# A two-layer graph kernel: joint softmax steps, another order of TensorE's blocks, and probabilities split before they are turned, by DMA

## The chip, the cores and the metric

One Trainium2 chip, of which the kernel uses one core. The metric is the time on the device in microseconds (us), lower is better. A core has TensorE (PE; its weight loads are shown apart, as PEld), VectorE (DVE), ScalarE (ACT), GpSimd (POOL) and SyncE (SP), which here only issues DMAs.

## The reference

The input x has 128 graphs of 64 nodes with 384 features, adj has a 64 x 64 matrix of weights for each graph. Two layers run one after the other, each with a residual:

```python
h = jnp.maximum(_layernorm(x, axis=-1), 0.0)
x = x + _L0_gnn_ref(h, adj, Wq, bq, Wk, bk, Wv, bv, beta)
h = jnp.maximum(_layernorm(x, axis=-1), 0.0)
x = x + _L1_gnn_ref(h, adj, Wl, bl, Ws, bs, Wr, br, ln_w, ln_b)
```

Layer 0 is attention with 12 heads of 32 features; an edge weight above 0 adds beta times the weight to the score, any other entry masks it:

```python
scores = jnp.einsum('bhqd,bhkd->bhqk', q, k) / jnp.sqrt(HD)
scores = jnp.where(adj_e > 0, scores + beta * adj_e, -9e15)
out = jnp.einsum('bhqk,bhkd->bhqd', jax.nn.softmax(scores, axis=-1), v)
```

Layer 1 runs this round twice, with its own weights each time:

```python
a = jax.nn.softmax(jnp.einsum('bid,bjd->bij', h, h) / temper, axis=-1)
delta = a * adjacency_matrix
attn = delta / (jnp.sum(delta, axis=-1, keepdims=True) + 1e-10)
ctx = einsum(attn * upper, h @ wl.T + b_l) + diag(attn)[..., None] * (h @ ws.T + b_s) + einsum(attn * lower, h @ wr.T + b_r)
h = jax.nn.relu(layernorm(ctx) * g + beta)
```

## The kernel before, in words

The work comes in 32 units of 4 graphs, so 256 nodes, which are two tiles (t) of 128 partitions with two graphs each. Three stages of different units run in each pass of the loop: A, the attention of unit i; E, the first round of layer 1 for unit i - 1; F, its second round for unit i - 2. The last steps on the output of unit i - 3 are done in the same pass. The first four and the last five passes are written out, the others are a hardware loop; all have the same order.

Precision: each f32 operand is split into an f16 high half and an f16 low half (the rest), and a product is the sum of three f16 products. So nearly every value has a step for its high half (ScalarE) and one for its low half (VectorE or GpSimd).

The order on each engine is written out by hand, in one body function for each, and engines wait for each other by counted semaphores. TensorE's order is the list FILLS: each entry is one fill of one of the eight PSUM banks, taken in turn, and wait_bank makes TensorE wait until the fill that had the bank before has been read. The blocks of a pass, in order, with the lines of the profile:

- QK (L379), three fills: q and k of unit i. ScalarE writes the high halves (L637), VectorE the low ones (L990). SyncE then copies q into the block-structured qx (L319, four DMAs), once q_lo has counted 3 and q_hi 3.
- TE, TF (L371): the normed features of E and F turned, f32 against the identity. TE's halves are written by ScalarE (L584) and VectorE (L902); TF's by ScalarE (L665, L667) and GpSimd (L809).
- V (L389), two fills. High half ScalarE (L672), low half VectorE (L1028).
- UE, UF (L406): the similarities of E and F, each 36 products with 64 columns, in a bank of its own. VectorE takes the maximum (L910, L913), ScalarE the exponential (L604), GpSimd multiplies with the adjacency split in three sides (L785, L775), VectorE sums and inverts (L919 to L931), ScalarE scales (L616) and VectorE writes the low half (L937): a chain that is run once for E and once for F.
- S (L474), four fills: the scores, 72 products against qx, so with the queries of two heads on partitions. VectorE scales and adds the mask (L975) and takes the maximum (L981), GpSimd subtracts it (L800), ScalarE takes the exponential in place (L629).
- DF, fills 0 to 2 (L419 twice, L389): weights of the second round on tile 0. The first two fills are the upper and lower side of one graph each, written in two halves of 64 partitions, the third is the node itself. VectorE adds the bias (L958), ScalarE writes the high half (L594), GpSimd the low half (L793).
- AF (L440): F's attention turned, f16, then copied by ScalarE (L624); DF, fills 3 to 5.
- P (L485), four fills: the f32 probabilities turned, 12 products. ScalarE copies them to px_hi (L703, eight steps of 64 partitions), VectorE writes px_lo (L1071, eight steps). px holds zeros where the keys of one graph meet the queries of the other.
- TA (L371): the normed features of unit i + 1 turned, halves by ScalarE (L712, L713) and GpSimd (L840).
- DE fills 0 to 2, CF (L455, F's context), AE, DE fills 3 to 5.
- O (L496), two fills: the probabilities times v, 72 products of 33 columns on the full array. VectorE divides by the sum (L1089, L1091), GpSimd adds x_res (L855).
- CE (L455): E's context. VectorE adds the node's own part (L967).

A norm is statistics on VectorE (L885, L889, and small steps on it up to L894), a power and a product on GpSimd (L761, L766) and the application on ScalarE (L577). After O, VectorE does both output steps, add_same of E, norm 1 (of the new x) and norm E; at the head of the next pass it does QK's fills 0 and 1, the two pairs of steps on c_F of the output (L1003, L1008), QK's fill 2, then TE.

SyncE's queue in a pass: the four qx copies; the store of a finished unit; x_old from x_mid, x_mid from x_res (copies inside the chip); x_res, adj_F, adj_E, adj for the scores; x_ln of the unit after next.

## Time and profile before

| | |
|---|---|
| median of three runs | 1489.94 us (1484.57 to 1521.57) |
| the profiled execution, its own time | 1484.57 us |
| its span, first to last instruction | 1482.8 us |
| mean granted TensorE clock | 0.961 of full |

The profile is one execution. Its page lists the busy time of each engine, the chain of waits and the groups of instructions by line and form; the trace behind it gives the instructions in order of time (the timeline) and the busy time, granted clock and DMA share of any stretch (the windows). In a row of the timeline the columns are start, length, engine, line, operation, what is written from what, and the count of merged instructions; in square brackets stand the idle time before it and what ended it. A row of a PE instruction begins before the last one has ended, since the matmuls are pipelined.

### The profile page before, as it was taken

Reading aid. Unit: us, or ns where it says so; the run is one execution under the profiler, and the core shown is the slowest. Engines: PE = TensorE matmul, PEld = TensorE weight load, DVE = VectorE, ACT = ScalarE, POOL = GpSimd, SP = SyncE. Lnnn points to the kernel's source line nnn. Section 1 sums busy time; section 2 is a strip of 40 time slices with the busy share of each in tenths; the row PEclk is TensorE's granted clock in tenths of the full one; section 3 lists DMA queues with packets and bytes.
Section 4 is the critical chain, followed back from the end, with each engine's and each line's share of the span. In section 5 each row is a group of like instructions: output and inputs, shape, how many; then the busy total and the mean of one; then the engine's idle time right before and its main releaser. Section 6 shows DMA issues by size and latency. Waiting matters only on the chain. (4 is left out here: it accounts for less than half of the span.)

```text
span 1482.8 us, 46745 instructions
## 1 busy us (share of the span) xinstructions
PE 1303.3 (88%) x16960; PEld 931.3 (63%) x16960; DVE 1284.5 (87%) x3133; ACT 806.3 (54%) x1884; POOL 861.1 (58%) x1079
## 2 busy tenths in 40 slices
PE   3799998889898889998889998888998888998885
PEld 2667666666666666666666666666666666666653
DVE  5778989988988888988889988888889989888865
ACT  4655555545555645555645655655655655654532
POOL 3556565566565666566656556656556556556553
PEclk9799999999999999999999999999999999999988
DMA  7211112222112222112222112222112222111200
GB/s 229 65 52 58 38 60 71 71 60 66 29 57 71 71 60 68 36 49 71 71 60 67 42 44 69 71 60 71 42 39 71 71 60 71 43 45 57 58 35 33
DMA packets 175463, 91.13 MB, mean 61 GB/s; under 512 B 138560, under 2 KB 167104, under 8 KB 175424
## 3 DMA queue, kind: packets, MB, share of 16 engines
q1 hardware_dynamic: 175424, 90.61, 21.1%
q8 instruction: 25, 0.41, 0.1%
q14 instruction: 14, 0.11, 0.0%
HBM read 40.25 MB, written 12.58 MB: 36 GB/s over the span
## 5 line engine op out<-in xcount | busy, mean ns | idle before, releaser
L793 POOL TENSOR_TENSOR d_half<-d_full,d_half 128x384 f16<-128x384 f32 x256 | 230.0, 919 | 172.2 <-ACT d_half L594 168.9
L594 ACT CAST d_half<-d_full 128x384 f16<-128x384 f32 x256 | 125.0, 512 | 207.1 <-DVE d_full L958 201.7
L419 PE MATMUL bank<-w_hi,hT_F 128*64 128x384 f16 x1536 | 223.3, 362 | 0.0
L419 PE MATMUL bank<-w_hi,hT_E 128*64 128x384 f16 x1536 | 199.9, 329 | 0.0
L379 PE MATMUL bank<-hT_A,w_hi 128*128 128x256 f16 x1152 | 193.0, 275 | 0.0
L809 POOL TENSOR_TENSOR hT_F<-hT_full,hT_F 128x256 f16<-128x256 f32 x96 | 91.9, 967 | 126.9 <-ACT hT_F L667 126.8
L379 PE MATMUL bank<-hT_A,w_lo 128*128 128x256 f16 x576 | 158.6, 275 | 6.2 <-POOL hT_A L840 6.2
L629 ACT ACTIVATE s<-s 128x768 f32<-128x768 f32 x64 | 53.9, 843 | 189.1 <-POOL s L800 189.1
L1071 DVE TENSOR_TENSOR px_lo<-bank,px_hi 64x384 f16<-64x384 f32 x256 | 141.9, 554 | 8.1 <-ACT px_hi L703 1.1
L800 POOL TENSOR_TENSOR s<-s,s_max 128x768 f32<-128x768 f32 x64 | 95.2, 1488 | 82.7 <-DVE s_max L981 82.7
L958 DVE TENSOR_TENSOR d_full<-bank,bias_rows 128x384 f32<-128x384 f32 x256 | 131.8, 553 | 10.2 <-PE bank L419 7.4
L419 PE MATMUL bank<-w_lo,hT_F 128*64 128x384 f16 x768 | 140.1, 361 | 0.0
L419 PEld LDWEIGHTS bank<-w_hi,hT_F 128*64 128x64 f16 x1536 | 96.4, 122 | 52.7 <-issue 2.4
L419 PE MATMUL bank<-w_lo,hT_E 128*64 128x384 f16 x768 | 126.7, 327 | 0.0
L703 ACT CAST px_hi<-bank 64x384 f16<-64x384 f32 x256 | 120.9, 472 | 7.0 <-PE bank L485 0.6
L379 PEld LDWEIGHTS bank<-hT_A,w_hi 128*128 128x128 f16 x1152 | 113.7, 99 | 13.6
L637 ACT ACTIVATE q_both<-bank,param_cols 128x256 f16<-128x256 f32 x96 | 41.4, 466 | 143.1 <-PE bank L379 143.1
L419 PEld LDWEIGHTS bank<-w_hi,hT_E 128*64 128x64 f16 x1536 | 86.9, 110 | 43.9 <-issue 5.7
L840 POOL TENSOR_TENSOR hT_A<-hT_full,hT_A 128x512 f16<-128x512 f32 x64 | 57.1, 913 | 95.0 <-ACT hT_A L713 95.0
L389 PE MATMUL bank<-w_hi,hT_F 128*128 128x384 f16 x384 | 104.7, 328 | 0.0
L389 PE MATMUL bank<-w_hi,hT_E 128*128 128x384 f16 x384 | 104.7, 328 | 0.0
L389 PE MATMUL bank<-w_hi,hT_A 128*128 128x384 f16 x384 | 98.8, 326 | 0.0
(157 smaller groups left out, 3691.8 us busy)
## 6 DMA issues: line engine op xcount, KB each, us to landing
x_ln<-x SPq DMA_DIRECT2D x32, 384.0 KB, 3.1
x_res<-x SPq DMA_DIRECT2D x32, 384.0 KB, 3.1
qx_both<-q_both SPq DMA_DIRECT2D x128, 96.0 KB, 2.3
x_mid<-x_res SPq DMA_DIRECT2D x32, 384.0 KB, 2.6
x_old<-x_mid SPq DMA_DIRECT2D x32, 384.0 KB, 2.9
out<-c_F SPq DMA_DIRECT2D x32, 384.0 KB, 2.5
adj<-adj SPq DMA_DIRECT2D x64, 64.0 KB, 2.4
adj_E<-adj SPq DMA_DIRECT2D x32, 64.0 KB, 2.6
```

Of the source, the lines that this page charges most:

```text
L379: last = nc.tensor.matmul(out_ap, wh[:, w, c, m * P:(m + 1) * P], h_[:, c, hh, node0:node0 + nodes], start=(n == 0), stop=(n == 3 * C - 1))
L389: last = nc.tensor.matmul(out_ap, h_[:, c, hh, t * P:(t + 1) * P], wh[:, w, c, :], start=(n == 0), stop=(n == 3 * C - 1))
L419: last = nc.tensor.matmul(out[side * N:(side + 1) * N, 0:D], h_[:, c, hh, at], wh[:, wround(r, which), c, :], start=(n == 0), stop=(n == 3 ...
L594: nc.scalar.copy(d_half[:, t, gr, 0, :], d_full[:, gr, :])\
L629: nc.scalar.activation(s[:, t, :, :], s[:, t, :, :], ACT.Exp).then_inc(sem["exp0"], 1)
L703: nc.scalar.copy(px[0][own, t, 2 * BP * b:2 * BP * (b + 1), g, :], ps("P", n)[own, 0:BP * P].rearrange("p (h q) -> p h q", q=N))\
L793: nc.gpsimd.tensor_tensor(d_half[:, t, gr, 1, :], d_full[:, gr, :], d_half[:, t, gr, 0, :], ALU.subtract)\
L800: nc.gpsimd.tensor_tensor(rows_of, rows_of, s_max[:, t, :].unsqueeze(2).to_broadcast([P, PAIRS * G, N]), ALU.subtract).then_inc(sem["s_sub ...
L809: nc.gpsimd.tensor_tensor(hT["F"][:, c, 1, :], hT_full[:, c, :], hT["F"][:, c, 0, :], ALU.subtract).then_inc(sem["tF_lo"], 1)
L840: nc.gpsimd.tensor_tensor(hT["A"][:, span, 1, :], hT_full[:, span, :], hT["A"][:, span, 0, :], ALU.subtract)\
L958: nc.vector.tensor_tensor(dst, ps(g, 3 * t + which)[:, 0:D], bias_rows[:, r, which // 2, :], ALU.add)\
L1071: nc.vector.tensor_tensor(px[1][at], ps("P", n)[own, 0:BP * P].rearrange("p (h q) -> p h q", q=N), px[0][at], ALU.subtract).then_inc(sem[" ...
```

## The change

1. *Joint softmax steps.* The chains of E and F become one, for the pair v = i - 1: UE and UF fill one bank U, E's tiles behind F's. The maximum, the three-sided adjacency (one DMA, one product in place of six), the weighing, the sums, the inverse and the diagonal are one instruction each over four tiles in place of two. The attention is scaled in f32 (four ScalarE steps), turned once as f32 (A, four products), and split behind the turn: high half ScalarE, low half VectorE, one step each.
2. *Order of TensorE's blocks.* QK, V, TE, TF, S, DE 0 to 2, U, DF 0 to 5, TA, A, DE 3 to 5, O, CF, CE. In FILLS four places stay empty where P's were. The bodies of the other engines follow: on VectorE the two pairs of steps on c_F stand between QK's fill 0 and 1, add_same F and norm F stand behind O; norm 0 stands behind U's maximum. d_full is doubled and d_half is one for E and one for F.
3. *Probabilities.* ScalarE takes the exponential twice, into p_nat's high half (f16) and into s (f32); GpSimd writes the low half. SyncE then turns both halves of a tile with one DMA (128 x 1536 f16), two DMAs a pass. P and the px steps go, with their zeros. O multiplies corners of 64 keys by 64 queries, 144 products of 33 columns, which alternate between the two graphs of a tile and between the tiles, so that the two banks are filled side by side; VectorE starts when both are full.
4. *Small moves.* The relu of the output goes to ScalarE and its residual to GpSimd, one step each in place of two VectorE steps; the small steps of a norm (epsilon, minus the mean) go from VectorE to GpSimd.

```diff
-    [("QK", k) for k in range(3)] + [("TE", 0), ("TE", 1)]
-    + [("TF", 0), ("TF", 1), ("V", 0), ("V", 1), ("UE", 0), ("UF", 0)] + [("S", k) for k in range(4)]
-    + [("DF", k) for k in range(3)] + [("AF", 0)] + [("DF", k) for k in range(3, 6)]
-    + [("P", k) for k in range(4)] + [("TA", 0), ("TA", 1)]
-    + [("DE", k) for k in range(3)] + [("CF", 0), ("CF", 1), ("AE", 0)] + [("DE", k) for k in range(3, 6)]
-    + [("O", 0), ("O", 1), ("CE", 0), ("CE", 1)]
+    [("QK", k) for k in range(3)] + [("V", 0), ("V", 1), ("TE", 0), ("TE", 1), ("TF", 0), ("TF", 1)]
+    + [("S", k) for k in range(4)] + [("DE", k) for k in range(3)] + [("U", 0)] + [("DF", k) for k in range(6)]
+    + 4 * [None] + [("TA", 0), ("TA", 1), ("A", 0)] + [("DE", k) for k in range(3, 6)]
+    + [("O", 0), ("O", 1), ("CF", 0), ("CF", 1), ("CE", 0), ("CE", 1)]
...
@@ SyncE
+                if live(i):
+                    if live(i - 1):
+                        sp.wait_ge(filled["O"], nth("O", i - 1, 1))
+                    for t in range(T):
+                        sp.wait_ge(sem["p_hi"], due("p_hi", i, t + 1))
+                        sp.wait_ge(sem["p_lo"], due("p_lo", i, t + 1))
+                        sp.nop(nofuse=True)
+                        sp.dma_start_transpose(pT[:, t, :, :, :].rearrange("p x a k -> p (x a) k"),
+                                               p_nat[:, t, :, :, :].rearrange("p x a k -> p (x a k)"))\
+                          .then_inc(sem["p_turned"], 16)
...
@@ TensorE
             def attend(i, u):
                 pe.wait_ge(sem["v_lo"], due("v_lo", u))
-                for t in range(T):
-                    wait_bank(pe, i, "O", t)
-                    pe.wait_ge(sem["p_lo"], due("p_lo", u, 4 * (t + 1)))
+                wait_bank(pe, i, "O", 0)
+                wait_bank(pe, i, "O", 1)
+                pe.wait_ge(sem["p_turned"], due("p_turned", u))
+                pe.nop(nofuse=True)
+                for first in range(2):
                     for h in range(H):
                         for n, (ph, vh) in enumerate(((1, 0), (0, 1), (0, 0))):
-                            last = nc.tensor.matmul(ps("O", t)[:, h * VC:(h + 1) * VC],
-                                                    px[ph][:, t, h, :, :].rearrange("p g q -> p (g q)"),
-                                                    v_half[vh][:, t, h, :], start=(n == 0), stop=(n == 2))
+                            for g in range(G):
+                                t = (first + g) % 2
+                                own = slice(g * N, (g + 1) * N)
+                                last = nc.tensor.matmul(ps("O", t)[own, h * VC:(h + 1) * VC],
+                                                        pT[own, t, ph, h // 2, (h % 2) * N:(h % 2 + 1) * N],
+                                                        v_half[vh][own, t, h, :], start=(n == 0), stop=(n == 2))
...
@@ ScalarE, body
+                if live(uO):
+                    act.wait_ge(sem["yb"], due("yb", uO))
+                    nc.scalar.activation(c_s["F"][:, :, :], c_s["F"][:, :, :], ACT.Relu).then_inc(sem["clipped"], 1)
...
+                nc.scalar.activation(p_nat[:, t, 0, :, :], s[:, t, :, :], ACT.Exp).then_inc(sem["p_hi"], 1)
                 nc.scalar.activation(s[:, t, :, :], s[:, t, :, :], ACT.Exp).then_inc(sem["exp0"], 1)
...
@@ GpSimd, body
                 if live(u0):
                     subtract_max(u0, 0)
+                if live(uE):
+                    weigh_lo("E", uE, 0)
+                if live(u0):
                     subtract_max(u0, 1)
                 if live(i + 1):
                     inverse_root("0", i + 1)
+                if live(u0):
+                    probabilities_lo(u0, 0)
+                if joint_live(v):
+                    weigh_adjacency(v)
                 if live(uF):
                     weigh_lo("F", uF, 0)
+                if live(u0):
+                    probabilities_lo(u0, 1)
+                if live(uF):
                     weigh_lo("F", uF, 1)
...
@@ VectorE, body
                 if live(u0):
                     query_key_lo(u0, 0)
-                    query_key_lo(u0, 1)
                 if live(uO):
...
                 if live(u0):
-                    query_key_lo(u0, 2)
...
+                    query_key_lo(u0, 1)
...
+                    query_key_lo(u0, 2)
...
+                if live(uF):
+                    add_same("CF", "F", uF, v, 0)
                 if live(u0):
                     norm_stats("1", u0, x_res, "x1")
-                if live(uE):
+                if live(uF):
+                    norm_stats("F", uF, c_s["F"], "c_readyF")
+                if live(uE):
+                    add_same("CE", "E", uE, v, T)
                     norm_stats("E", uE, c_s["E"], "c_readyE")
```

## Rows read from the trace of the kernel before

**Rows 1.** The page: busy us, share of the span, instructions of each engine

```profile
...
PE 1303.3 (88%) x16960; PEld 931.3 (63%) x16960; DVE 1284.5 (87%) x3133; ACT 806.3 (54%) x1884; POOL 861.1 (58%) x1079
...
```

**Rows 2.** Timeline of PE, 702 to 738 us

```profile
...
702.00 0.18 PE L496 MATMUL bank<-v_hi,px_lo 128*128 128x33 f16 x1
...
703.90 1.17 PE L455 MATMUL bank<-d_half,aT_E 128*64 128x384 f16 x12
705.00 0.28 PE L379 MATMUL bank<-hT_A,w_lo 128*128 128x256 f16 x1
...
712.52 0.33 PE L389 MATMUL bank<-w_hi,hT_A 128*128 128x384 f16 x1
...
715.53 0.76 PE L406 MATMUL bank<-hT_E 128*64 128x64 f16 x36
717.82 0.76 PE L406 MATMUL bank<-hT_F 128*64 128x64 f16 x36 [1.52 <-POOL hT_F L809]
718.51 0.20 PE L474 MATMUL bank<-k_hi,qx_both 128*128 128x64 f16 x1
...
720.71 0.35 PE L419 MATMUL bank<-w_hi,hT_F 128*64 128x384 f16 x2
...
727.84 0.59 PE L440 MATMUL bank<-ident_h,a_pack_F 128*128 128x128 f16 x4 [2.44 <-DVE a_pack_F L937]
...
734.25 1.47 PE L485 MATMUL bank<-ident,s 128*128 128x128 f32 x12
...
736.30 0.35 PE L419 MATMUL bank<-w_hi,hT_E 128*64 128x384 f16 x2
...
```

**Rows 3.** Windows: us, busy of PE, PEld, DVE, ACT, POOL, clock, DMA, GB/s

```profile
...
726.00:728.00 2.00, 0.16 (x2) 0.19 (x3) 2.00 (x3) 0.42 (x1) 1.51 (x1) 0.94 0.29 66
728.00:730.00 2.00, 2.00 (x16) 1.10 (x16) 1.92 (x9) 0.68 (x2) 0.69 (x1) 0.50 0.00 0
730.00:732.00 2.00, 2.00 (x20) 1.24 (x18) 1.85 (x5) 2.00 (x5) 1.86 (x3) 0.71 0.00 0
...
```

**Rows 4.** Timeline of SP: first qx copies of units 3 and 31

```profile
...
134.26 2.74 SPq L319 DMA_DIRECT2D qx_both<-q_both  x4
...
1376.69 2.75 SPq L319 DMA_DIRECT2D qx_both<-q_both  x4
...
```

**Rows 5.** Timeline of DVE, 704 to 712 us

```profile
...
704.28 0.56 DVE L1091 TENSOR_TENSOR hT_full<-bank,o_rsum 128x384 f32<-128x384 f32 x1
704.75 1.13 DVE L967 SCALAR_TENSOR_TENSOR c_E<-c_E,diag_E,bank 128x384 f32<-128x384 f32 x2
705.80 1.01 DVE L885 BATCH_NORM_STATS2 stats<-x_res 128x6 f32<-128x384 f32 x2
...
709.14 0.88 DVE L990 SCALAR_TENSOR_TENSOR q_both<-bank,param_cols,q_both 128x256 f16<-128x256 f32 x2 [0.29 <-issue]
...
711.38 1.14 DVE L1003 SCALAR_TENSOR_TENSOR c_F<-c_F,mv_F,param_rows 128x384 f32<-128x384 f32 x2
...
```

**Rows 6.** Timeline of SP, qx copies, and their time to landing

```profile
...
711.20 2.78 SPq L319 DMA_DIRECT2D qx_both<-q_both  x4
...
DMA to landing us min/median/max: 2.3/2.3/2.4
...
```

**Rows 7.** Groups by form: busy us, mean ns of one, idle before

```profile
...
L793 POOL TENSOR_TENSOR d_half<-d_full,d_half 128x384 f16<-128x384 f32 x256 | 230.0, 919 | 172.2 <-ACT d_half L594 168.9
...
L800 POOL TENSOR_TENSOR s<-s,s_max 128x768 f32<-128x768 f32 x64 | 95.2, 1488 | 82.7 <-DVE s_max L981 82.7
...
L761 POOL TENSOR_TENSOR rstd<-ve,half_power 128x2 f32<-128x2 f32 x64 | 44.8, 701 | 89.7 <-DVE ve L891 89.5
...
```

**Rows 8.** Timeline of POOL and ACT, 721 to 725 us

```profile
...
721.17 0.99 POOL L775 TENSOR_TENSOR ea_F<-am_F,u_F 128x384 f32<-128x384 f32 x1
...
724.38 0.68 ACT L616 ACTIVATE a_pack_F<-ea_F,rden_F 128x128 f16<-128x128 f32 x2
...
```

**Rows 9.** DMA issues: size of one, median us from issue to landing

```profile
...
x_mid<-x_res SPq DMA_DIRECT2D x32, 384.0 KB, 2.6
...
```

More of the change, by code:

```diff
@@ L106 @@
[L106 to L113 removed]
+    "u_exp": 1, "d_hiE": 4, "d_hiF": 4,
@@ L513, in body @@
                         last.then_inc(filled["QK"], 1)
+                if live(u0):
+                    for t in range(T):
+                        wait_bank(pe, i, "V", t)
+                        dense(ps("V", t)[:, 0:D], WV, hT["A"], t).then_inc(filled["V"], 1)
                 if live(uE):
@@ new lines, in attention_scale @@
+            def attention_scale(v):
+                act.wait_ge(sem["ea"], due("ea", v))
+                act.wait_ge(sem["rden"], due("rden", v))
+                if joint_live(v - 1):
+                    act.wait_ge(filled["A"], nth("A", v - 1, 0))
+                for tile in joint_tiles(v):
+                    last = nc.scalar.activation(attn[:, tile, :, :], ea[:, tile, 0:2, :], ACT.Identity,
+                                                scale=rden[:, tile:tile + 1])
+                last.then_inc(sem["attn"], 1)
@@ new lines, in attention_hi @@
+            def attention_hi(v):
+                act.wait_ge(filled["A"], nth("A", v, 0))
+                if live(v - 1):
+                    if live(v - 2):
+                        act.wait_ge(filled["CF"], nth("CF", v - 2, 1))
+                    act.wait_ge(filled["CE"], nth("CE", v - 1, 1))
+                span = joint_span(v)
+                nc.scalar.copy(aT[:, 0, span, :], ps("A", 0)[:, span.start * P:span.stop * P]
+                               .rearrange("p (t i) -> p t i", i=P)).then_inc(sem["a_hi"], 1)
@@ L751, in zero_fill @@
                 for half in range(2):
-                    nc.gpsimd.memset(qx[half].rearrange("p a b c -> p (a b c)").bitcast(F32), 0.0)
-                for half in range(2):
-                    last = nc.gpsimd.memset(px[half][:, :, :, :, :].rearrange("p t h g q -> p (t h g q)").bitcast(F32),
-                                            0.0)
+                    last = nc.gpsimd.memset(qx[half].rearrange("p a b c -> p (a b c)").bitcast(F32), 0.0)
                 last.then_inc(zeroed, 1)
             def inverse_root(which, u):
+                pool.wait_ge(sem["mv" + which], due("mv" + which, u))
+                pool.nop(nofuse=True)
+                nc.gpsimd.tensor_scalar(ve[which][:, :], mv[which][:, :, 1], LN_EPS["01EF".index(which)], None, ALU.add)\
+                    .then_inc(sem["ve" + which], 1)
+                if which != "F":
+                    nc.gpsimd.tensor_scalar(neg_mean[which][:, :], mv[which][:, :, 0], -1.0, None, ALU.mult)\
+                        .then_inc(sem["neg_mean" + which], 1)
                 pool.wait_ge(sem["ve" + which], due("ve" + which, u))
@@ new lines, in side_adjacency @@
+            def side_adjacency(v):
+                pool.wait_ge(sem["adjs_in"], due("adjs_in", v))
+                if joint_live(v - 1):
+                    pool.wait_ge(sem["ea"], due("ea", v - 1))
+                span = joint_span(v)
+                tiles = span.stop - span.start
+                nc.gpsimd.tensor_tensor(am[:, span, :, :], adjs[:, span, :].unsqueeze(2).to_broadcast([P, tiles, 3, N]),
+                                        sides[:, :, :].unsqueeze(1).to_broadcast([P, tiles, 3, N]), ALU.mult)\
+                    .then_inc(sem["am"], 1)
@@ L941, in weigh_full, with attention_lo @@
+            def attention_lo(v):
+                dve.wait_ge(sem["a_hi"], due("a_hi", v))
+                span = joint_span(v)
+                nc.vector.tensor_tensor(aT[:, 1, span, :], ps("A", 0)[:, span.start * P:span.stop * P]
+                                        .rearrange("p (t i) -> p t i", i=P), aT[:, 0, span, :], ALU.subtract)\
+                    .then_inc(sem["a_lo"], 1)
             def weigh_full(g, stage_, r, u, t):
+                of = t if stage_ == "E" else 1 - t
                 for which in range(3):
@@ L971, in score_sums @@
             def score_sums(u, t):
+                if live(u - 1):
+                    dve.wait_ge(sem["p_lo"], due("p_lo", u - 1, t + 1))
                 for b in range(2):
```

492 lines of the change are left out of this document (206 added, 286 removed).

## The prediction, made before the changed kernel was run

> **What bounds the kernel now.** I read the page's busy shares first [rows 1]: TensorE 88% and VectorE 87% of the span, GpSimd 58%, ScalarE 54%. Two engines near the top say that neither alone sets the pace, so next came TensorE's timeline over one pass of the loop, from the end of attention's product (the L496 block, "O" below) to the next one [rows 2]. Back to back, the blocks there cost: CE 703.90 to 705.00, so 1.1 us, and CF the same; QK with TE and TF 705.00 to 712.52, 7.5; V 3.0 to 715.53; each similarity 0.65; the scores S 718.51 to 720.71, 2.2; three weigh fills 4.6 (720.71 to 725.40, where the idle time starts, less the overlap of two blocks); the 18 f32 turns of P and TA 734.25 to 736.30, so 0.114 each, P 1.4 and TA 0.7; O 1.9; AF and AE about 0.9. The sum is 39.6. The timeline shows two holes: 1.52 us ahead of UF (waiting for GpSimd's low half of hT_F) and 2.44 us ahead of AF (waiting for VectorE's low half of the attention). The windows after the second hole [rows 3] show the granted clock at 0.94, 0.50 and 0.71 of full over 2 us each: after 2.4 us of idling it is at the lower level, 1.2 GHz, and it is whole again before 732. The loss is 0.12 + 1.00 + 0.58 = 1.7 us. 39.6 + 1.5 + 2.4 + 1.7 = 45.2, and a pass takes about that. So the pass is TensorE's work plus two waits plus a slow clock, and 5.6 us of it are there to be won.
>
> The mean pass comes from SyncE's first qx copy of a unit [rows 4]: unit 3 at 134.26, unit 31 at 1376.69, so 28 passes in 1242.4 us, 44.37 each. The remaining 240.4 us of the 1482.8 us span are ramp and tail.
>
> **TensorE's own work after the change.** Gone: P (1.4) and AF with AE (0.9). Added: four f32 turns of A, 4 x 0.114 = 0.5. O becomes 144 products of 64x64 corners in place of 72. Its price is not in the trace; bounds: U issues 36 products of 64 columns, in pairs of column halves, in 0.76 us less one latency of 0.20, 15.5 ns each [rows 2]. If pairs of corners stream 33 columns at that pace, 144 cost 144 x 15.5 x 33/64 = 1.15 us; if each costs what one costs in today's O (1.9/72 = 26 ns), 3.8 us. I take 15.5 ns each, as the nearest row in shape: 2.2. TensorE's pass is then 2.2 (CF, CE) + 7.5 + 3.0 + 2.2 + 4 x 4.6 + 1.3 + 0.7 + 0.5 + 2.2 = 38.0 us. Without a hole that would win 6 us a pass.
>
> **VectorE loses about 9 us a pass, GpSimd gains about 5, and neither total is the bound.** VectorE gives up the eight px_lo steps, both a_pack steps, the last add of the output and half of each joint step; GpSimd takes the probabilities' low half (two steps of 128x768), the output add, and the small steps of the norms. What matters is who waits in the new order, so I walk one pass, with 0 at the end of O.
>
> **The head: scores come late.** SyncE copies q into qx once VectorE has written q_lo number 3, the first half of its second QK step. Before the change, VectorE had after O only its second output step, add_same E, the norms 1 and E and then two QK steps. Afterwards its list is: output steps twice (0.23 + 0.56 and gaps, 1.7), add_same F 1.13, norm 1 1.3 (1.01 plus the aggregates), norm F 1.3, add_same E 1.13, norm E 1.3, QK step 0.9, two pairs on c_F of 1.14 less overlap, 2.2, and half a QK step, 0.5 [rows 5]. That is 11.5 us. Then the copies: four issues last 2.78 us, so the last begins 2.1 us after the first, and lands 2.3 us after that [rows 6]: 4.5 with the hand-over. qx is there at 16.0. TensorE has by then done CF, CE, QK, V, TE, TF: 2.2 + 7.5 + 3.0 = 12.7. A hole of 3.3 us opens ahead of S. It takes the place of the two that go, and it is longer than the 2.44 us one after which the clock fell. I charge the same 1.7 us, so S ends at 16.0 + 2.2 + 1.7 = 19.9. Moving UE and UF away from before S, and V ahead of TE, costs nothing of its own: V covers the wait for the norms, and the halves of hT_E that DE needs are written while TensorE waits for S.
>
> **The middle.** DE's first three fills end at 24.5, U at 25.8, DF at 35.0, TA at 35.7. Behind U runs a chain over three engines: maximum and negation 0.6, norm 0 on VectorE (queued there next) 1.3, its root on GpSimd 1.4 (power 0.70 and three steps near 0.2), low half of probabilities 0, then the joint weighing of the adjacency, then DF's first two low halves, then low half of probabilities 1. For GpSimd's 128x768 steps: two of 0.92 for the same width in f16 out give 1.84, the subtraction of the maximum 1.49 [rows 7]; I take 1.8. The joint weighing is two of 0.99 [rows 8], 2.0. So: 26.4, 27.7, 29.1, 30.9, 32.9, 34.7, 36.5. From the end of that weighing to ScalarE's scaling it takes today 722.16 to 724.38, 2.2 us [rows 8]; four scalings at 0.34 make 1.4: the attention is ready at 36.5, and A, due at 35.7, waits 0.8. A ends at 37.0, DE's last three fills at 41.6, O at 43.8.
>
> **The transfer that turns the probabilities.** Each moves 384 KB. The second is issued at 36.5, and O needs it at 41.6: 5.1 us of cover. No row shows a transfer that turns. The plain copy of 384 KB inside the chip lands in 2.6 us [rows 9]; the four qx copies, 384 KB together in runs of 128 bytes, take 4.4 us from the first issue to the last landing. Upper end: twice that, 8.8, as a guess for the turning of 2-byte elements. I take 4.5 to 5, hidden. The first one has 5.4 us ahead of the second. SyncE queues nothing urgent behind them: the next x_ln load, and the next qx copies 20 us later.
>
> The Trainium skill ("Advanced Engine Details and Errata", "X-Bar Transpose (TRN2)") says that transposing DMAs on this chip are as fast as regular ones. By it the transfer would land in the 2.6 us of the copy and the sum would be the same; no row can show it.
>
> ScalarE loses 4 us of px_hi and gains a second exponential per half and the output's relu; at 54% busy it is late only where the walk names it. GpSimd's list behind the last low half (DF's second pair 1.8, x_res 1.9, hT_A 1.8, DE's second pair 1.8) ends near 44, when CE needs it at 44.9: about 1 us of cover, so any GpSimd step that is slower than I take it shows in the pass.
>
> **The sum.** A pass of 43.8 us against 44.37: 28 x 43.8 = 1226.4, plus 240.4 of ramp and tail left as they are (short passes, bound by latencies that shorten in one place and lengthen in another), plus 1.8 us between span and time of the profiled execution (1484.57 and 1482.8): 1468.6. The profiled execution is the fastest of the three and 5 us under their median of 1489.94. Forecast 1469 us, 1.4% under the median; about 2% is what a measurement of this kernel can tell from no change.
>
> **Rivals.**
> 1. *The clock holds.* The hole of 3.3 us falls so that the clock doesn't drop, or drops inside the hole. For it: the 1.52 us hole cost no clock. Against: the 2.44 us one did, and this one is longer. 43.8 - 1.7 = 42.1; 28 x 42.1 + 242.2 = 1421. Chance 0.22. The mirror of it, a cheaper O at 1.15 us, gives 29 us and is in its range.
> 2. *The transfer is late (slower).* One mechanism: p_lo of the second half is the last of GpSimd's chain, and the turning takes longer than 5.1 us. From 5.7 us on the change loses. At 8 us each pass is 2.9 longer: 1469 + 81 = 1550. For it: small runs, and a queue that only moves plain rows in this trace. Against: 4.4 us for the small-run copies. Chance 0.24.
> 3. *VectorE is not late.* If the list after O were done by the time TensorE reaches S, only A's 0.8 would be left: 38.8 a pass, 28 x 38.8 + 242.2 = 1329. Against it stand durations that are all measured. Chance 0.05.
> 4. *Small products have a floor.* At 25 ns for each of 144, O takes 3.6, 1.4 more: 28 x 1.4 = 39, 1508. Today's O runs at 26 ns with 33 columns, whose streaming would be half of that, so something other than columns sets it; but U's 15.5 ns speaks against a floor for products that alternate between parts of the array. Chance 0.11. The Trainium skill ("TensorE: Matmul & The Clock Gate", "Wait — 56ns, not 53.3ns?") has this rule: start-to-start never drops below about 25 ns, however small N is. By U's row the trace disagrees for pairs.
>
> The forecast has 0.38. Faster by over 2% (under 1460): rivals 1 and 3 and a third of the forecast's own spread, 0.39. Within 2%: 0.34. Slower (over 1520): most of rival 2 and a little of the rest, 0.27. The forecast's own range is 1440 to 1500. For 8 in 10 I go from 1400, the clock held and O cheap (1421 less 20), to 1560, rival 2 a little past its 1550. Rival 3 and the far end of the transfer are left out.
>
> **What would show it.** Right: the chain of waits has TensorE (or its weight loads) ahead of the scores waiting for the qx copies, some 3 us in each of 28 passes, and no wait ahead of UF; the clock is low over the scores; VectorE's busy share falls to near 70% and GpSimd's rises above 70%. The turning transfers land in under 5 us and nothing at the O block waits for them. Wrong: a wait of O for the transfer (rival 2); no wait ahead of S (rival 3); a block of O near 3.6 us (rival 4); a mean clock above 0.98 (rival 1).

## The result and the profile after

The changed kernel takes 1524.75 us (median of 12 runs, 1522.94 to 1527.54). Run beside it, the kernel before took 1505.82 us (12 runs, 1484.57 to 1523.13). The ratio is 1.0246, 95% interval 1.0229 to 1.0262: slower. The kernel before has two levels, six of its 12 runs at 1484.57 to 1493.46 us and six at 1518.17 to 1523.13, and the ratio is taken to the lower one; against the upper level the changed kernel is within 0.5%. In the three later groups of runs its medians were 1521.58, 1494.69 and 1488.45 us. So an edit of the changed kernel is read below against 1525 us, and the ratio to the kernel before is given beside it. The changed kernel itself was not run again in those groups; its 12 runs lie within 0.3%.

The page of the changed kernel: span, busy us, share and instructions; the chain that ended last; a part of the DMA issues:

```profile
span 1525.0 us, 49158 instructions
...
PE 1290.4 (85%) x18752; PEld 933.9 (61%) x18752; DVE 991.2 (65%) x2149; ACT 736.9 (48%) x1693; POOL 1009.0 (66%) x1207
...
PE 40%; DVE 28%; issue 13%; POOL 6%; DMA 6%; SPq 5%; DVEq 1%; ACT 1%; POOLq 1%; ACTq 0%
...
pT<-p_nat SPq DMA_TRANSPOSE x64, 3.7
```

Against [rows 1] VectorE is 293 us lighter and GpSimd 148 us heavier, and TensorE is 13 us lighter. None of that reached the time, and TensorE's waits say why (engine, line, what it waited for: us in total, times, longest):

```profile
PE bank L480 <- DMA qx_both<-q_both: 115.7, 32, 4.7
PE bank L383 <- DVE d_full L984: 45.5, 29, 2.2
PE bank L383 <- ACT x_ln L585: 27.6, 3, 10.9
PE bank L383 <- ACT c_E L585: 10.0, 2, 7.2
...
PE bank L499 <- DMA pT<-p_nat: 3.5, 1, 3.5
```

Two waits recur in each pass: scores (L480) for the qx copies, 3.8 us, which was forecast, and the turn TA (L383) for VectorE's reading of a bank (L984), 1.6 to 1.8 us, which was not. O (L499) waits for the turned probabilities once in the whole run.

TensorE's timeline of one pass of the changed kernel, the first row of each block of interest:

```profile
723.63 1.17 PE L461 MATMUL bank<-d_half_F,aT 128*64 128x384 f16 x12
...
725.70 0.28 PE L391 MATMUL bank<-hT_A,w_lo 128*128 128x256 f16 x1
...
739.85 0.23 PE L480 MATMUL bank<-k_hi,qx_both 128*128 128x64 f16 x1 [3.84 <-DMA qx_both<-q_both]
...
748.00 0.76 PE L416 MATMUL bank<-hT_E 128*64 128x64 f16 x36
...
758.27 0.60 PE L383 MATMUL bank<-ident,x_ln 128*128 128x128 f32 x4
760.65 0.44 PE L383 MATMUL bank<-ident,x_ln 128*128 128x128 f32 x2 [1.78 <-DVE d_full L984]
761.12 0.66 PE L446 MATMUL bank<-ident,attn 128*128 128x128 f32 x4
761.70 0.35 PE L429 MATMUL bank<-w_hi,hT_E 128*64 128x384 f16 x2
...
766.32 0.20 PE L499 MATMUL bank<-v_hi,pT 64*64 64x33 f16 x2
...
768.71 0.52 PE L461 MATMUL bank<-d_half_F,aT 128*64 128x384 f16 x4
```

With 0 at the end of O (723.63), as in the prediction, the reader can lay the two beside each other: QK at 2.1 (2.2 forecast), scores at 16.2 (16.0), U at 24.4 (24.5), TA at 34.6 (35.0), A at 37.5 (36.5), the last DE fills at 38.1 (37.0), O at 42.7 (41.6), the end of O at 45.1 (43.8). The windows over the scores (us, busy of PE, PEld, DVE, ACT, POOL, clock, DMA, GB/s) answer to [rows 3]:

```profile
738.00:740.00 2.00, 0.15 (x4) 0.16 (x5) 1.53 (x4) 2.00 (x6) 2.00 (x3) 0.85 0.93 232
740.00:742.00 2.00, 2.00 (x41) 2.00 (x40) 0.57 (x2) 0.50 (x2) 1.24 (x2) 0.50 0.65 255
742.00:744.00 2.00, 2.00 (x43) 1.80 (x42) 1.97 (x4) 0.00 (x0) 0.39 (x1) 0.79 0.48 195
```

The clock loss is 0.30 + 1.00 + 0.42 = 1.7 us, as charged. Such a loss, called a low below, doesn't come once in every pass. Windows over whole passes, two of the changed kernel and then two of the kernel before:

```profile
690.10:735.10 45.00, 39.64 (x589) 28.94 (x588) 30.35 (x67) 22.55 (x53) 31.17 (x37) 0.96 0.30 76
780.20:826.30 46.10, 40.73 (x590) 29.51 (x588) 30.41 (x67) 22.73 (x53) 31.17 (x37) 0.93 0.30 74
```

```profile
666.20:711.20 45.00, 40.94 (x532) 29.15 (x531) 40.08 (x98) 24.88 (x59) 26.65 (x33) 0.96 0.20 58
756.20:799.50 43.30, 39.24 (x532) 28.37 (x531) 38.80 (x98) 24.70 (x59) 26.71 (x33) 1.00 0.21 61
```

Windows of 1 us over the last 28 passes of each give the count. The kernel before has 17 lows, one in each of 17 passes of 45 us, and none in 11 passes of 43.3; it loses 29 us by them. The changed kernel has 36: one in each of 20 passes, most of them of 45.0 to 45.1 us, and two in each of 8 passes, of 45.7 to 46.2; it loses 61 us.

What happened ahead of TA is on three engines at once. VectorE, then ScalarE, GpSimd and SyncE over the same stretch of the changed kernel:

```profile
756.81 0.95 DVE L943 TENSOR_REDUCE side_sum<-ea 128x12 f32<-128x768 f32 x1 [2.29 <-POOL ea L786]
757.79 0.17 DVE L946 TENSOR_REDUCE easum<-side_sum 128x4 f32<-128x12 f32 x1
758.06 0.47 DVE L949 SCALAR_TENSOR_TENSOR den<-esum,easum 128x4 f32<-128x4 f32 x1
758.57 0.18 DVE L952 RECIPROCAL rden<-den 128x4 f32<-128x4 f32 x1
758.78 1.35 DVE L954 TENSOR_TENSOR diag<-side_sum,rden 128x4 f32<-128x4 f32 x1
760.05 1.01 DVE L984 TENSOR_TENSOR d_full<-bank,bias_rows 128x384 f32<-128x384 f32 x2
```

```profile
758.83 1.28 ACT L625 ACTIVATE attn<-ea,rden 128x128 f32<-128x128 f32 x4 [3.48 <-issue]
```

```profile
754.96 1.81 POOL L786 TENSOR_TENSOR ea<-am,u_s 128x768 f32<-128x768 f32 x1
756.73 1.78 POOL L806 TENSOR_TENSOR d_half_F<-d_full,d_half_F 128x384 f16<-128x384 f32 x2
758.47 1.64 POOL L821 TENSOR_TENSOR p_nat<-s,p_nat 128x768 f16<-128x768 f32 x1
```

```profile
755.07 6.53 SPq L364 DMA_TRANSPOSE pT<-p_nat  x2
```

VectorE idles 2.3 us for GpSimd's weighing of the adjacency, and does its sums; the one on four elements per partition (diag, L954) takes 1.35 us and ends as GpSimd's step beside it ends (758.78 + 1.35 = 760.13; 758.47 + 1.64 = 760.11). Only then does it read DF's fill 3, whose bank TA's second fill wants. The attention itself was ready at 758.83 + 1.28 = 760.11, 36.5 on the walk.

SyncE's first qx copies of units 3 and 31 [rows 4 for the kernel before]:

```profile
146.06 2.75 SPq L322 DMA_DIRECT2D qx_both<-q_both  x4
...
1413.34 2.73 SPq L322 DMA_DIRECT2D qx_both<-q_both  x4
```

That is 1267.3 us for 28 passes, 45.26 each (44.37 before, 43.8 forecast), and 1525.0 - 1267.3 = 257.7 us for ramp and tail (240.4 before). Of the 42 us by which the span grew, 25 lie in the passes and 17 in ramp and tail.

### The profile page after: what moved, and what is told of

It is laid out like the page before. It is cut to its first block, busy times and chain, and to the rows that moved or that the text cites. A ratio compares the mean times of both kernels' runs of the same rounds, so it can differ in the third digit from the quotient of the medians.

```text
span 1525.0 us, 49158 instructions
## 1 busy us (share of the span) xinstructions
PE 1290.4 (85%) x18752; PEld 933.9 (61%) x18752; DVE 991.2 (65%) x2149; ACT 736.9 (48%) x1693; POOL 1009.0 (66%) x1207
## 4 chain that ended last, share of the span: by engine, by line
PE 40%; DVE 28%; issue 13%; POOL 6%; DMA 6%; SPq 5%; DVEq 1%; ACT 1%; POOLq 1%; ACTq 0%
PE bank L429 15%; PE bank L480 7%; PE bank L401 7%; PE bank L499 5%; DMA qx_both<-q_both 5%; SPq L322 4%; DVE stats L913 4%; POOL ea L786 4%; PE bank L416 3%; DVE c_F L993 2%; DVE c_E L993 2%; DVE q_both L1018 2%; DVE stats_F L913 2%; DVE stats_E L913 2%; DVE side_sum L943 2%
## 5 line engine op out<-in xcount | busy, mean ns | idle before, releaser
L480 PE MATMUL bank<-k_hi,qx_both 128*128 128x64 f16 x1536 | 115.2, 230 | 115.7 <-DMA qx_both<-q_both 115.7
L429 PE MATMUL bank<-w_hi,hT_F 128*64 128x384 f16 x1536 | 200.5, 329 | 0.0
L480 PEld LDWEIGHTS bank<-k_hi,qx_both 128*128 128x128 f16 x1536 | 110.8, 123 | 123.3 <-issue 110.3
L984 DVE TENSOR_TENSOR d_full<-bank,bias_rows 128x384 f32<-128x384 f32 x256 | 138.9, 553 | 69.3 <-PE bank L429 64.7
L806 POOL TENSOR_TENSOR d_half_E<-d_full,d_half_E 128x384 f16<-128x384 f32 x128 | 115.3, 914 | 86.0 <-ACT d_half_E L603 86.0
L644 ACT ACTIVATE p_nat<-s 128x768 f16<-128x768 f32 x64 | 54.0, 843 | 222.6 <-POOL s L813 222.6
L653 ACT ACTIVATE q_both<-bank,param_cols 128x256 f16<-128x256 f32 x96 | 41.4, 465 | 218.1 <-PE bank L391 218.1
L806 POOL TENSOR_TENSOR d_half_F<-d_full,d_half_F 128x384 f16<-128x384 f32 x128 | 114.4, 914 | 42.1 <-ACT d_half_F L603 42.1
L429 PE MATMUL bank<-w_lo,hT_F 128*64 128x384 f16 x768 | 127.5, 328 | 0.0
L429 PEld LDWEIGHTS bank<-w_hi,hT_F 128*64 128x64 f16 x1536 | 87.9, 111 | 45.4 <-issue 10.1
L480 PE MATMUL bank<-k_lo,qx_both 128*128 128x64 f16 x768 | 112.5, 230 | 0.0
L829 POOL TENSOR_TENSOR c_F<-c_F,x_old 128x768 f32<-128x768 f32 x32 | 57.6, 1801 | 79.3 <-ACT c_F L668 79.3
L821 POOL TENSOR_TENSOR p_nat<-s,p_nat 128x768 f16<-128x768 f32 x64 | 105.1, 1643 | 1.9 <-ACT s L645 1.9
```

The source lines that it names most:

```text
L429: last = nc.tensor.matmul(out[side * N:(side + 1) * N, 0:D], h_[:, c, hh, at], wh[:, wround(r, which), c, :], start=(n == 0), stop=(n == 3 ...
L480: last = nc.tensor.matmul(dst, qx[qh][:, c * UG + graph, slot:slot + 2, :].rearrange("p h q -> p (h q)"), k_half[kh][:, c, graph * N:(grap ...
L806: nc.gpsimd.tensor_tensor(d_half[stage_][:, t, gr, 1, :], d_full[:, of, gr, :], d_half[stage_][:, t, gr, 0, :], ALU.subtract)\
L821: nc.gpsimd.tensor_tensor(p_nat[:, t, 1, :, :], s[:, t, :, :], p_nat[:, t, 0, :, :], ALU.subtract)\
L984: nc.vector.tensor_tensor(dst, ps(g, 3 * t + which)[:, 0:D], bias_rows[:, r, which // 2, :], ALU.add)\
```

## The experiments

"The run with ..." stands below for the changed kernel with that edit. The numbers of all of them, before each is told (pass: mean of the last 28, from the qx copies; clock: granted, over the profiled run):

| run | median us (lowest to highest, runs) | ratio to before, 95% | pass us | clock |
|---|---|---|---|---|
| second QK step first | 1496.21 (1495.93 to 1496.89, 4) | 0.9836 (0.9814 to 0.9858) | 44.2 | 0.933 |
| filler products | 1501.89 (1501.05 to 1503.98, 4) | 0.9876 (0.9853 to 0.9900) | 44.4 | 0.975 |
| other banks | 1496.10 (1493.57 to 1498.77, 10) | 1.0042 (1.0018 to 1.0066) | 44.3 | 0.938 |
| other banks, weighing earlier | 1474.99 (1472.69 to 1476.00, 4) | 0.9690 (0.9667 to 0.9713) | 43.6 | 0.926 |
| all three | 1413.82 (1413.11 to 1415.49, 4) | 0.9294 (0.9272 to 0.9316) | 41.6 | 0.961 |
| and clip later | 1411.22 (1409.30 to 1413.11, 4) | 0.9436 (0.9396 to 0.9475) | 41.4 | 0.963 |
| and adjacency later | 1366.28 (1363.48 to 1368.91, 4) | 0.9177 (0.9134 to 0.9219) | 39.9 | 0.978 |
| norm steps back | 1535.37 (1534.72 to 1536.72, 4) | 1.0262 (1.0220 to 1.0305) | 45.7 | 0.933 |
| before, c_F pairs moved | 1485.60 (1482.80 to 1487.07, 7) | 0.9935 (0.9910 to 0.9961) | 44.4 | 0.960 |
| before, probabilities alone | 1524.45 (1520.62 to 1526.27, 4) | 1.0183 (1.0137 to 1.0228) | 45.5 | 0.938 |

The kernel before that belongs to each ratio had 1521.58 us for the first, second, fourth and fifth row, 1488.45 us for the rows "other banks" and "and adjacency later", 1494.69 us for the rest. The first of these is its upper level, so the ratios of those four rows and those of the others are not to be set side by side.

**1. VectorE's second QK step ahead of the two pairs on c_F.** The hole ahead of the scores, shortened at its source:

```diff
 query_key_lo(u0, 0)
+query_key_lo(u0, 1)
...
-query_key_lo(u0, 1)
```

The two pairs stand where the diff leaves lines out.

> Changed kernel with one move: VectorE does QK's second low-half step right behind the first, ahead of the two pairs of steps on c_F. Theory 1 (places): a changed pass of 45.1 us is 38 us of TensorE's work, a 3.8 us hole ahead of the scores, 1.7 us of slow clock behind it, and a 1.8 us hole inside TA; each is set where it stands. q_lo 3 comes 2.0 us earlier, the hole ahead of the scores falls from 3.8 to 1.8 us, and a hole of that size costs no clock: 45.1 - 2.0 - 1.7 = 41.4 us a pass, 1525 - 28 x 3.7 = 1421 us; if the clock still falls, 43.1 and 1469. Rival (chain): the ring is closed by the chain over VectorE, ScalarE and GpSimd from the scores to the attention and the transfer, which doesn't get shorter, so that the hole comes back ahead of A or O: above 1500.

28.5 us are gained, less than expected. Its waits:

```profile
PE bank L383 <- DVE d_full L984: 59.6, 29, 2.2
PE bank L480 <- DVE k_lo L1018: 55.4, 27, 2.1
```

The hole ahead of the scores fell from 3.8 to 2.1 us, and its releaser changed: no longer the qx copies but the low half of k, late because ScalarE clips the output, behind the pairs on c_F, before it writes k's last high half. At the same time the wait at TA grew from 45.5 to 59.6 us. The mechanism is there, but TA takes back 0.5 of the 1.9 us a pass that the hole gives, and the lows stay: 37 in 28 passes, behind the shorter hole too and, in 10 passes, behind the stall at TA as well. The usual pass with one low is 43.8 us, those with two are 45.2 to 45.4.

**2. Filler products in the hole.** The clock's price alone: 18 products on operands long ready are issued while the scores wait, so their results are overwritten.

```diff
 def scores(i, u):
+    wait_bank(pe, i, "S", 0)
+    for n in range(FILLER):      # 18
+        nc.tensor.matmul(ps("S", 0)[:, 0:D], hT["A"][:, 0, 0, 0:P], w_hi[:, WV, n % C, :], ...)
     pe.wait_ge(sem["qx_moved"], due("qx_moved", u))
```

> Changed kernel with 18 products of 384 columns (2.9 us at full clock) put into the hole ahead of the scores, on a bank that the scores overwrite; the result is not touched. It prices the clock alone, the wait for the qx copies stays. Theory 1: TensorE idles under 1 us there, the clock stays up over the scores, 1.7 us less a pass: 1525 - 28 x 1.7 = 1477. Rival (the clock's dip is covered, since VectorE's chain behind the scores sets the end): no change, 1520 to 1530.

The clock rises to 0.975, yet 23 us come off and not 48. The waits show where the rest is:

```profile
PE bank L384 <- DVE d_full L989: 65.0, 29, 2.3
PE bank L485 <- DMA qx_both<-q_both: 26.6, 28, 1.8
```

TensorE now reaches TA earlier and waits 65.0 us there where it waited 45.5: of 1.7 us of clock a pass 0.7 are given back at the gate behind. Three lows are left of 36, and the usual pass is 44.2 us.

**3. Other banks.** TA's fills, A, the last DE fills, CF and CE sit in banks that are read early; nothing else moves.

```diff
-    return {fill: n % 8 for n, fill in enumerate(FILLS) if fill}
+    out = {fill: n % 8 for n, fill in enumerate(FILLS) if fill}
+    out.update({("TA", 0): 7, ("TA", 1): 0, ("A", 0): 3, ("DE", 3): 4, ("DE", 4): 5, ("DE", 5): 6,
+                ("CF", 0): 5, ("CF", 1): 6, ("CE", 0): 3, ("CE", 1): 4})
+    return out
```

> The changed kernel with other PSUM banks alone (TA's two fills, A, DE 3 to 5, CF and CE sit in banks whose last readers are done early), GpSimd's order untouched. Theory A (two gates in a row): TA's hole of 1.8 us for the reading of DF's fill 3 goes, but the attention, scaled by ScalarE 1.3 us behind the sums that wait for GpSimd's weighing, is ready no earlier, so TensorE waits 1.0 to 1.5 us at A in place of at TA; the pass is shorter by 0.3 to 0.6 us and the time lies 10 to 20 us below the changed kernel's (1505 to 1515 where that has 1525). Rival B (the banks are the whole cost): no wait at A above 0.4 us, the time is that of the run with banks and weighing order together, 1475.

Its waits:

```profile
PE bank L483 <- DMA qx_both<-q_both: 115.6, 32, 4.8
PE bank L449 <- ACT attn L628: 30.8, 30, 1.9
```

The wait at TA is gone, and one of 1.0 us for the attention stands behind it, as theory A said. Its size was off: the pass is 1.0 us shorter and not 0.3 to 0.6, the time 29 us under the changed kernel's. So the bank conflict alone is worth 1.0 us a pass; passes with one low are 44.1 us for 45.05.

**4. The same banks, and GpSimd weighs the adjacency ahead of the first low half of the probabilities.**

```diff
-probabilities_lo(u0, 0)
 weigh_adjacency(v)
+probabilities_lo(u0, 0)
```

> Changed kernel with another map of PSUM banks for TA, A, DE 3 to 5, CF and CE, so that TA's second fill no longer waits for VectorE to have read DF's fill 3, and with GpSimd's weighing of the adjacency ahead of the low half of probabilities 0. Theory 1: the 1.8 us hole in TA goes, and the attention is ready 1.7 us earlier, so before A is due: 2.2 us less a pass, 1525 - 62 = 1463; O then waits for the turned probabilities by at most 0.5 us. Rival (chain): the hole moves to O, which waits for the transfer, or to CF: above 1500.

50 us are gained over the changed kernel, 21 of them over run 3: a GpSimd step of 1.64 us no longer stands ahead of the weighing, and the wait at A is gone too. The hole ahead of the scores is untouched (115.9 us in 32 times). The time lies 12 us above the 1463 expected, and the lows account for that: passes with one are 42.8 to 43.1 us (the last one apart), 2.1 less than the changed kernel's and so nearly the 2.2 expected, but 15 of the 28 passes have two, and most of these are of 44.0 to 44.2 us.

**5. Edits 1, 3 and 4 together.**

> Both moves together (second QK step first; other banks and the adjacency weighed first). Theory 1: the gains add up, 3.7 + 2.2 = 5.9 us a pass, 39.2 us a pass, 1525 - 165 = 1360 us, under the kernel before. Rival (chain): less than half of that, above 1440.

1413.82 us. Alone, the parts gave 28.5 and 50 us; together they give 111, short of the 165 expected. The surplus over the sum is in the lows: 14 here, where the changed kernel has 36, run 1 has 37 and run 4 has 43. Compared at one low a pass, the parts nearly add up: 45.05 - 1.25 - 2.1 = 41.7, and the pass here is 41.5. It is 41.5 us in nearly every pass, with a low or without one, so the clock is no longer what sets it. Why the lows become fewer isn't shown.

**6. And ScalarE's clip behind v's high half, GpSimd's three-sided adjacency ahead of the output's add.** Meant to free k's last high half.

```diff
@@ ScalarE
-                    nc.scalar.activation(c_s["F"][:, :, :], c_s["F"][:, :, :], ACT.Relu).then_inc(sem["clipped"], 1)
...
                             .then_inc(sem["v_hi"], 1)
+                    nc.scalar.activation(c_s["F"][:, :, :], c_s["F"][:, :, :], ACT.Relu).then_inc(sem["clipped"], 1)
@@ GpSimd
+                    side_adjacency(v)
                     nc.gpsimd.tensor_tensor(c_s["F"][:, :, :], c_s["F"][:, :, :], x1_old[:, :, :], ALU.add)\
...
-                    side_adjacency(v)
```

> e5 with one move more: ScalarE does the relu of the output behind v's high halves instead of ahead of QK's last high half, and GpSimd builds the three-sided adjacency ahead of the output's last add. In e5 the scores wait 2.0 us for k_lo, which waits for ScalarE's list. Theory 1: k_lo comes before TensorE is there, and the qx copies (4.5 us behind q_lo 3) are the next to be late, by about 1 us: 41.5 - 1.0 = 40.5 us a pass, 1414 - 28 = 1386. Rival (TensorE's work itself now bounds, or GpSimd's list): under 10 us of gain, above 1404.

A miss: 2.6 us gained in place of 28. The hole of 2.05 us stayed and its releaser was still k's low half, although ScalarE was no longer late. VectorE, then GpSimd in this run:

```profile
719.17 2.67 DVE L1034 SCALAR_TENSOR_TENSOR c_F<-c_F,mv_F,param_rows 128x384 f32<-128x384 f32 x2
721.77 1.14 DVE L1039 SCALAR_TENSOR_TENSOR c_F<-c_F,rstd_F,param_rows 128x384 f32<-128x384 f32 x2
```

```profile
719.09 1.81 POOL L800 TENSOR_TENSOR am<-adjs,sides 128x768 f32<-128x768 f32 x1 [0.30 <-issue]
```

The first pair of steps takes 2.67 us, the second, of the same form, 1.14. The first one started just after a GpSimd step of 1.81 us, and one of its two steps (2.22 us at most in this run, 0.61 as a rule) lasted until that was over. The edit had put those two side by side. The windows over the scores that follow in this run:

```profile
724.00:726.00 2.00, 1.98 (x38) 1.98 (x39) 2.00 (x5) 2.00 (x6) 2.00 (x2) 0.52 0.00 0
726.00:728.00 2.00, 2.00 (x42) 1.90 (x41) 1.97 (x5) 1.27 (x3) 1.87 (x3) 0.62 0.44 160
```

**7. The same, with the three-sided adjacency behind GpSimd's first subtraction of the maximum**, where GpSimd idled.

```diff
-side_adjacency(v)
...
 subtract_max(u0, 0)
+side_adjacency(v)
```

> The run with the clip of the output behind v's high half, with one more move: GpSimd's three-sided adjacency stands behind its first subtraction of the maximum, where GpSimd idled 2.2 us, and no longer beside VectorE's pair of steps on c_F. Theory A (a GpSimd step stretches VectorE's steps between SBUF operands): the pair on c_F goes back from 2.7 to 1.1 us, k's low half is ready 1.5 us earlier, TensorE's hole ahead of S falls from 2.05 us to 0.5 to 0.8, the pass from 41.4 to 40.0 to 40.7 us, and the time from 1411 to 1370 to 1392 us. Rival B (the stretch has another cause than GpSimd's step): the pair stays above 2.2 us, the hole at 2 us, the time within 5 us of 1411.

```profile
697.33 1.14 DVE L1034 SCALAR_TENSOR_TENSOR c_F<-c_F,mv_F,param_rows 128x384 f32<-128x384 f32 x2
698.38 1.14 DVE L1039 SCALAR_TENSOR_TENSOR c_F<-c_F,rstd_F,param_rows 128x384 f32<-128x384 f32 x2
```

```profile
PE bank L483 <- DMA qx_both<-q_both: 51.9, 32, 1.8
```

```profile
702.00:704.00 2.00, 2.00 (x72) 1.95 (x67) 1.97 (x5) 1.99 (x5) 1.84 (x3) 1.00 0.13 48
```

The rows are of VectorE, of the waits and of the window over the scores. The pair is back at 1.14 us, and the time falls by 45 us, more than theory A gave. The hole shrank less than it said (1.7 us, and the qx copies end it again), but the clock is 1.00 over the scores where run 6 had 0.52 and 0.62 in two windows of 2 us, a loss of 0.96 + 0.76 = 1.7 us. The pass fell by 1.55 us, as much as VectorE's pair shortened by (1.53). The clock is not where that comes from, as two passes of run 6 show, the first with a low and the second without:

```profile
677.60:719.00 41.40, 39.23 (x588) 28.80 (x586) 30.91 (x67) 22.24 (x53) 31.06 (x37) 0.96 0.33 82
760.40:801.80 41.40, 37.99 (x588) 27.93 (x587) 30.78 (x67) 22.23 (x53) 31.07 (x37) 1.00 0.32 82
```

Twelve of its 28 passes have a low, 16 have none, and nearly all are 41.4 us. So the clock was not the bound there; VectorE's list up to k's low half was, by the equal lengths. In run 7 no pass has a low. This version is 8% faster than the lower level of the kernel before.

**8. The norms' small steps back on VectorE** (epsilon and minus the mean, as in the kernel before).

> The changed kernel with the small steps of the norms (epsilon, minus the mean) back on VectorE. Theory 1: three norms stand on VectorE's path between O and q_lo 3, each 0.27 us longer (1.57 against 1.30), so the hole ahead of the scores grows by 0.8 us: 1525 + 23 = 1548. Rival (VectorE at 65% busy has room, GpSimd is the longer chain and gets shorter): 1525 or less.

10.6 us slower than the changed kernel, half of what the theory gave: the wait of the scores grew from 115.7 to 134.8 us, the one at TA fell from 45.5 to 35.2.

**9. The kernel before with the two pairs on c_F between its QK steps 0 and 1**, so the cover of its qx copies.

```diff
 query_key_lo(u0, 0)
-query_key_lo(u0, 1)
...
+query_key_lo(u0, 1)
 query_key_lo(u0, 2)
```

> The kernel before with VectorE's two pairs of steps on c_F (2.2 us) between its first and second QK step, where the change has them, and nothing else. Theory 1: the qx copies of before land 2.9 us ahead of the scores, so 2.2 us are covered: no change (ratio 0.995 to 1.005). Rival (every step put ahead of q_lo 3 costs its length): 28 x 2.2 = 62 us more, ratio 1.04.

No loss: the kernel before has cover for these 2.2 us (18 lows, and passes of 43.3 and 45.0 us as before). What the list of the changed kernel has beyond them ahead of q's last low half is add_same F and norm F.

**10. The kernel before with the change of the probabilities alone** (p_nat split, turned by DMA, corners), its own order and its own two softmax chains kept.

> The kernel before with the probabilities' part of the change alone: two exponentials, low half on GpSimd, turned by DMA, products of 64x64 corners, no P block and no px steps; the softmax chains, the order of the other blocks and the small moves stay as before. Theory 1: TensorE loses P's 1.4 us and O gains 0.5, the two holes of before stay, so 0.9 us a pass: 25 us less, ratio 0.983. Rival (the transfer or GpSimd's longer list makes the loss): O waits for the transfer or CE for the low halves, ratio 1.00 or above.

A miss, 1.8% slower (1.4 to 2.3). P's 1.4 us of TensorE's work are gone, and come back as waiting:

```profile
PE bank L455 <- DVE a_pack_F L952: 101.6, 30, 3.6
PE bank L386 <- ACT c_E L588: 30.3, 31, 4.6
PE bank L421 <- POOL hT_F L819: 28.6, 32, 3.4
PE bank L386 <- ACT x_ln L588: 28.3, 3, 10.6
```

The wait ahead of AF grew from the 2.44 us of [rows 2] to 3.4 us. The one ahead of TF (L386, 1.0 us) is new; here VectorE starts the output steps only when both banks of O are full, which would let norm E end later, but this was not run alone. The wait ahead of UF (L421) shrank, from 45.3 to 28.6 us. The lows are 36 in 28 passes, as in the changed kernel, where the kernel before has 17: the usual passes are 44.8 to 45.3 us, so no longer than its passes with a low, and nine with two lows are 46.3 to 46.5. Run 11, which took as long as the kernel before of this row, has 23 lows. The 13 more are worth 22 of the 30 us lost. O waits for the transfer once in the whole run.

**11. The kernel before once more**, for its uneven times.

> The kernel before itself, for a second profile of it. Where its time falls on the upper level (1517 to 1523 us) and the passes are what differs, the mean pass is 45.0 us or more, with no pass of 43.3 us, and the clock over each turn of AF is down; where it falls on the lower level (1484 to 1493 us), passes of 43.3 and 45.0 us are mixed as in the first profile, mean near 44.4 us. Rival: the level is one of the ramp or of the clock as a whole, and the passes are mixed in both.

1494.68 us, mean pass 44.68. Passes of 43.3 to 43.5 us (8 of 28) and 45.0 us are mixed, with three of 46.2 to 46.4; in the first profile 11 of 28 were short. The short ones have no low, the three longest have two. No profile lies on its upper level, near 1520 us, but the granted clock of its runs goes with the time: 0.961 where they take 1483 to 1485 us, 0.950 at 1504.63 and 0.936 to 0.942 at 1517 to 1525. Lost to the clock are thus about 58 us on the lower level and 96 on the upper one (estimates: time times one less clock), a difference as large as that of the times. More lows make the upper level; what makes them more frequent stays open.

## Why the prediction was wrong

The forecast was 1469 us, 1.4% under the median before; the changed kernel is 2.5% slower than the lower level of the one before. That it lies inside the wide range of 1400 to 1560 is luck: the upper end was set for a late transfer, which didn't come. The sum of the prediction closes on the measured time with two terms: 28 passes are 1.46 us longer each than the walk said (41 us), and ramp and tail are 17 us longer (1468.6 + 41 + 17 = 1527; the profiled execution has 1526.9).

- **The head: right.** The scores start at 16.2 for 16.0 forecast, behind a hole of 3.84 us (3.3 forecast), ended by the qx copies in each pass. Run 1 shows VectorE's list as its cause, run 9 that the kernel before had cover there.
- **The clock: right over the scores, counted wrongly over the passes.** 1.7 us are lost over the scores in each pass, but 8 of 28 passes lose 3.4, which makes them 0.6 to 1.2 us longer, 0.3 in the mean of all passes. And the prediction read one pass of the kernel before as typical, while 11 of 28 there lose nothing: its passes of 43.3 us are the ones that the change gave up. The sum for a pass of the kernel before, 45.2 us (its first part adds up to 39.5 and not 39.6), is that of a pass with a low, where the mean is 44.37. Passes with one low take 45.0 to 45.3 us before and mostly 45.0 to 45.1 after, so at equal clock the change won next to nothing, where 1.2 us a pass were forecast. That the clock would hold (rival 1) is refuted: no pass of the profile is as short as 43.3 us. Run 2 shows the loss to be worth 23 us only, as long as the gate at TA stands behind it.
- **The middle: the step that failed.** "DF at 35.0, TA at 35.7 ... the attention is ready at 36.5, and A, due at 35.7, waits 0.8." TensorE was at TA at 34.6 (35.0 forecast) and the attention was ready at 36.5, as forecast. But TA was taken for 0.7 us of work that waits for nothing, and its second fill needs the bank of DF's fill 3. VectorE reads that one behind the attention's sums, in the order in which its list is written. The walk followed the attention along VectorE, ScalarE and TensorE, and never asked what is queued behind the sums on VectorE and who waits for that. TA stalls 1.78 us, A starts 1.0 late, and everything behind it as well: two thirds of the 1.46 us. The rest is the second lows (0.3) and O (0.2). Run 3 prices it: with other banks the pass is 1.0 us shorter, all else the same. Runs 3 and 4 show the gate behind it, the GpSimd step ahead of the weighing, 0.7 us more.
- **Inside that stall, a step that was no term of the sum.** diag lasts 0.16 us in the kernel before, on two elements per partition (median of VectorE's rows for it), and the walk gave it nothing. In the changed kernel, on four, its shortest row is 0.16 us too, but its median is 1.35 us, beside GpSimd's low half of probabilities 1, which the change puts there. Of the 1.78 us at TA, 1.2 are this stretch, worked out from the two lengths; no run took it away alone.
- **O: right within 0.2 us.** It takes 768.71 - 766.32 = 2.4 us for 2.2, so 16.6 ns for each of 144 products; a floor of 25 ns (rival 4) is refuted.
- **The transfer: right.** 3.7 us to landing for each (4.5 to 5 taken), and O waits for it once in 32 passes, so rival 2, the slower one with most of the chance, is refuted. The kernel got slower by another way than any rival said.
- **VectorE's load.** Rival 3 is refuted: VectorE was late, though 293 us lighter. Its share fell to 65% (near 70% forecast), and GpSimd's rose to 66%, not above 70%.
- **Ramp and tail: mis-sized, taken as unchanged.** They are 17 us longer. In the ramp TA waits three times for x_ln, 27.6 us in all, where the kernel before waited once for it, 10.9 us, and 11.2 us at P, which is gone; the first transfer is waited for as well, 3.5 us. The waits for the norms at the tail are 15.0 us against 9.3. No run was made on these alone, and they are not shown to be the cause: run 7 has the same waits (27.6, 3.5 and 14.9 us), yet its ramp and tail are 1362.2 - 28 x 39.89 = 245 us, 12 less than the changed kernel's. The cause of the 17 us stays open.

## What to carry to other kernels

When work is taken from an engine that waits in turn on others, walk every bank's reader as well as every value's: a fill that has no late operand can still wait for a reader that stands behind someone else's sums. Two parts can be worth more together than the sum of each alone (28.5 and 50 us, and 111 together), so a small result of one part doesn't say that the part is bad. Where the clock falls in some passes and not in others, count those passes first: here the parts nearly add up once passes with the same number of lows are compared, and a mean over all passes hides it. And put a step of VectorE on two on-chip operands, however small, where no GpSimd step is under way, if someone waits for it.

## What the runs showed of the hardware

- **A GpSimd step holds up some VectorE steps until it ends.** The step on c_F (128x384, both operands in SBUF) takes 0.61 us alone and up to 2.2 beside GpSimd's product of 1.8 us (runs 6 and 7); diag (128x4) takes 0.16 us at the shortest and 1.35 in the median. Steps that read a PSUM bank kept their length beside GpSimd's (d_full, 0.55). The Trainium skill ("SBUF — State Buffer", "Who interferes with whom") has this as a rule: a VectorE instruction with two SBUF inputs and a GpSimd one that reads SBUF exclude each other, and the later one blocks until the first is through. This case's traces agree.
- **A transfer that turns 128 x 1536 f16 (384 KB), SBUF to SBUF, lands in 3.7 us**; the plain copy of 384 KB from one tile to another (x_mid from x_res) takes 2.6 to 2.7. The Trainium skill ("Advanced Engine Details and Errata", "X-Bar Transpose (TRN2)") calls such transfers as fast as regular ones; here they are 1 us slower.
- **Products of 64x64 corners with 33 columns, alternating between corners and banks, start every 16.6 ns** (144 in 2.4 us), against 26 ns for 33 columns on the full array in the kernel before.
- **A hole of the same length sometimes costs the clock and sometimes not.** The 2.45 us hole of the kernel before is followed by 1.00 in 11 of 28 passes (43.3 us) and by a low in 17 (45 us). Behind the 2.0 us holes ahead of the scores the clock fell in nearly every pass of run 1, in 14 of 28 passes of run 5 and in 12 of 28 of run 6; the holes of 3.8 us in the changed kernel cost 1.7 us in 20 passes and 3.4 in 8; those of 1.7 us in run 7 cost nothing in any. What decides between them was not tried.
